# Second attention of a four-layer network: the projection of the step before stands between the first and the second turning

### What does this kernel compute?

```python
Q = query @ Wq.T + bq
K = key_value @ Wk.T + bk
V = key_value @ Wv.T + bv
# 16 heads of 32
scores = jnp.einsum('bhsd,bhtd->bhst', Q, K) * scale
attn = jax.nn.softmax(scores, axis=-1)
ctx = jnp.einsum('bhst,bhtd->bhsd', attn, V)
return ctx @ Wo.T + bo
```

### Which lines change?

In each step the call that projects the mix of step i-1 now stands behind turn 0 and ahead of turns 1 to 3; before, it stood behind all four. No operation is added or removed, and no wait is changed.

```diff
                 if i == 0:
                     pe.wait_ge(q_copied, 2)
-                for j in range(GH):
-                    turn(i, j)
+                turn(i, 0)
                 if i:
                     project(i - 1)
+                for j in range(1, GH):
+                    turn(i, j)
                 if query_of(i):
                     pe.wait_ge(pt_copied, i * GH + 4)
                     query(*query_of(i), bank_v)
```

### Where does the old version spend its time?

The page is one execution under the profiler, slowest core; times in us unless marked ns, Lnnn a source line. Parts: engine busy times, 40 slices in busy tenths (PEclk is TensorE's granted clock), DMA queues, the critical chain, the costliest instruction groups (busy, mean ns, idle before and its releaser), DMA issues. The chain is left out here.

```text
span 2645.3 us, 34842 instructions
## 1 busy us (share of the span) xinstructions
PE 2398.7 (91%) x10421; PEld 1413.4 (53%) x10422; DVE 992.7 (38%) x2413; ACT 656.1 (25%) x1456; POOL 463.8 (18%) x616
## 2 busy tenths in 40 slices
PE   7898999988888899998989999695999999789898
PEld 4344444453664566666546654253656665345476
DVE  5534353534334333334412224651222221612375
ACT  2344443530110433433101110110111111051221
POOL 6000000003122100000321114234111111700061
PEclk9999999988999899999889999777999999989999
DMA  9101010013774000000436664150544452561220
GB/s 371 68 1 33 0 33 0 0 33 112 254 227 126 28 17 5 13 13 23 139 102 203 197 194 118 48 160 25 162 131 152 157 170 71 155 211 43 83 84 28
DMA packets 151926, 263.88 MB, mean 100 GB/s; under 512 B 16406, under 2 KB 80510, under 8 KB 151325
## 3 DMA queue, kind: packets, MB, share of 16 engines
q1 hardware_dynamic: 117789, 186.08, 21.8%
q0 software_dynamic: 19072, 49.35, 6.5%
q10 hardware_dynamic: 14976, 27.27, 2.7%
HBM read 212.77 MB, written 49.88 MB: 99 GB/s over the span
## 5 line engine op out<-in xcount | busy, mean ns | idle before, releaser
L360 POOL DMA_INDIRECT slot_list<-token_ids,slots x64 | 62.0, 969 | 620.2 <-DVEq L546 601.3
L924 PE MATMUL bank<-f2r_wd,f2b_hT 128*128 (+1 forms) x300 | 137.2, 593 | 1.4 <-DVE f2b_hT L1028 1.4
L250 PE MATMUL bank<-ident,xn 112*128 112x112 f32 x256 | 59.3, 399 | 86.5 <-DVE xn L226 86.5
L905 PE MATMUL bank<-f2r_wg,f2b_xT 128*128 x400 | 128.9, 466 | 1.6 <-ACT f2b_xT L961 1.3
L905 PE MATMUL bank<-f2r_wu,f2b_xT 128*128 x400 | 126.5, 459 | 0.0
L1355 PE MATMUL bank<-l0a_vo,l0a_zT 128*112 128x512 f32 x256 | 115.5, 594 | 2.9 <-DVE l0a_zT L1513 2.9
L1325 PE MATMUL bank<-l_kvcT,xnT 128*112 128x375 f32 x256 | 98.4, 508 | 20.7 <-DVE l0a_qrT L1485 20.7
L1416 ACT ACTIVATE l0a_p<-l0a_p,l0a_low 112x375 f32<-112x375 f32 x128 | 77.1, 607 | 115.2 <-DVE l0a_low L1506 114.0
L1015 DVE TENSOR_TENSOR f2b_h<-bank,f2b_acted 128x352 f32<-128x352 f32 x50 | 26.2, 525 | 205.9 <-PE bank L905 205.9
L360 POOL DMA_INDIRECT slot_list<-token_ids,slots_in x32 | 31.2, 974 | 408.5 <-DVEq L546 399.3
L1496 DVE CUSTOM_DVE_ANT_0 l0a_p<-bank,xn 112x375 f32<-112x375 f32 x128 | 70.3, 549 | 83.5 <-PE bank L1327 83.3
(11 more groups left out here) (374 smaller groups left out, 4470.0 us busy)
## 6 DMA issues: line engine op xcount, KB each, us to landing
slot_rows<-zeros SPq DMA_DIRECT2D x2, 7424.0 KB
slot_rows<-f2b_y ACTq DMA_DIRECT2D x50, 256.0 KB, 3.7
f1r_wg<-in_l_wg SPq DMA_DIRECT2D x16, 704.0 KB, 4.6
f1r_wu<-in_l_wu SPq DMA_DIRECT2D x16, 704.0 KB, 6.4
f2r_wg<-in_l_wg SPq DMA_DIRECT2D x16, 704.0 KB, 4.4
f2r_wu<-in_l_wu SPq DMA_DIRECT2D x16, 704.0 KB, 6.2
xn<-in_l_w_ffn SPq DMA_DIRECT2D x11, 768.0 KB, 4.2
l_raw<-in_l_w_ffn SPq DMA_DIRECT2D x11, 768.0 KB, 4.2
```

The source lines that it names most:

```text
L250: mm = pe.transpose(s.bank[n % 4][:, k * TOK:(k + 1) * TOK], s.xn[:, n, k * 128:(k + 1) * 128], s.ident[0:TOK, 0:TOK])
L360: pool.indirect_dma_start(s.slot_list, bass.IndirectOffsetOnAxis(ap=slots[:, k, b:b + 1], axis=0), s.token_ids[:, b:b + 1], None, **bound) ...
L905: mm = pe.matmul(bank[:, 0:width], xT[:, v, k, :], w[:, bass.ds(at, 1), k, :].rearrange("p o f -> p (o f)"), start=(k == 0), stop=(k == KD ...
L924: mm = pe.matmul(bank_y[v][:, :], hT[0:fn, v, c, :], wd[0:fn, bass.ds(at, 1), c, :].rearrange("p o f -> p (o f)"), start=(c == 0), stop=(c ...
```

### What were the times without the change?

| what | value |
|---|---|
| time of the profiled execution | 2647.07 us |
| span of its trace | 2645.3 us |
| TensorE (PE) busy | 2398.7 us, 91% |
| VectorE (DVE) busy | 992.7 us, 38% |
| ScalarE (ACT) busy | 656.1 us, 25% |
| the turnings, L1689, all steps | 66.5 us busy, 17.9 us idle before them |
| the projections, L1715 (31 of the 32) | 31.8 us busy |
| the keys, L1656 | 86.0 us busy |

### What did the forecast say?

The prediction took TensorE's matmuls to bound the second attention, so only gaps could be won. 25 x 0.44 - 6 x 0.2 = 9.8 us saved gave 2638.5 us, 8 times in 10 between 2633 and 2645.

### What happened to the run time?

The edit hardly moved the run time (-0.39%).

The changed kernel took 2636.21 us, the median of five runs from 2633.51 to 2643.05, against 2646.59 us for the kernel before, five runs from 2644.77 to 2649.71. The ratio is 0.9961, 95% interval 0.9945 to 0.9977, so the change saves about 10 us, between 6 and 15.

The account below looks back on a forecast made before the run.

Parts of the forecast that it names:

- TensorE sets the pace and only gaps can be won: Second attention: a plain step takes 10.79 us, almost all TensorE matmuls, so only gaps between them can be won.
- Turn 1 moves 0.26 us, not 0.86: Plain step: with the 0.86 us projection behind turn 0, turn 1 starts at about 1075.33 instead of 1075.07, 0.26 later.
- The projection's inputs are ready long before: Projection behind turn 0: its inputs are ready long before, and VectorE's addition behind it only moves earlier; no size given.
- The copies of turns 1 and 2 move as much as turn 1, and 0.44 us are won per plain step: Pair of copies ends at about 1076.86 instead of 1076.60; keys start 0.44 us earlier in each of 25 plain steps.
- The six steps with a query lose 0.2 us: Query waits for the fourth copy, which comes 0.26 later with nothing covering the wait; each step grows about 0.2 us.
- Slower by the granted clock: Denser TensorE granted 0.95 instead of 1.00 adds some 18 us to the 360 us stage, about 2656 us; slower: 0.05.
- The total, 9.8 us forecast: Second attention: 25 plain steps winning 0.44 us each, less six query steps losing 0.2 us each, save 9.8 us.

### Why was the prediction right, and which term was off?

**The main cause.** Before, TensorE stood idle between the first and the second turning of each step (turn 0 and turn 1): turn 1 shares a bank with the values and waits for VectorE's bias copy, and right behind it turn 2 waits for ScalarE's first copy of a turned matrix, which comes only after all four exponentials. The projection, 0.86 us of matmuls whose inputs are ready early, now runs in that hole. A plain step, one without a query, went from 10.79 to 10.14 us. The cause is shown: with the projection cut to 8 of its 512 columns a plain step fell from 10.79 to 10.14 us in the old place but only from 10.14 to 10.05 in the new, so the same 504 columns cost 0.65 us there and cost 0.09 here. With the projection one turning later the gain was gone (10.73 us). With VectorE's addition behind the projection held back by 1.55 us nothing changed (10.14 us), so the gain doesn't come from the projection's early end.

**TensorE sets the pace and only gaps can be won: right.** The profile shows how small such a gap looks. The busy time of the engines from 900 to 1210 us (TensorE's first, the granted clock third from the end), before and then after:

```profile
900.00:1210.00 310.00, 294.85 (x2810) 207.74 (x2808) 120.85 (x218) 121.86 (x252) 0.00 (x0) 1.00 0.04 11
```

```profile
900.00:1210.00 310.00, 298.25 (x2935) 213.56 (x2932) 128.02 (x230) 123.25 (x260) 0.00 (x0) 1.00 0.04 11
```

TensorE was busy 95% and 96%, while the plain step became 6% shorter. The Trainium skill ("Perfetto Trace Analysis", section "Identifying the Most-Contended Engine") says that the busy share of matmuls is not a good measure of how close a kernel is to the engine's limit, because they are pipelined. On the share this trace agrees. What showed the gap was the distance of two starts: 0.91 us from turn 0 to turn 1, where two turnings without a wait between them start 0.33 apart (their six matmuls show 0.81 us, the three of one turning 0.48). The hole was thus 0.58 us, more than the 0.42 us of idle time beside the row.

**Turn 1 moves 0.26 us, not 0.86: right.** It moved from 0.91 to 1.18 us behind turn 0.

**The projection's inputs are ready long before: right.** In the kernel before, VectorE had written the mix at 1071.92, 4.7 us before the projection began at 1076.63; only its place in TensorE's program held it back. The Trainium skill ("PSUM — Partial Sum Buffer", section "Engine vs sequencer instructions") says that matmuls start and complete in program order; this trace agrees.

**The copies of turns 1 and 2 move as much as turn 1, and 0.44 us are won per plain step: this term was too small.** The step won 0.65 us. The sum shifted the whole chain behind turn 1 rigidly, but that chain held a second wait: before, turn 2 waited for the first copy, and its weights came 0.46 us behind turn 1's start. With turn 1 later the first copy is over in time, turn 2 follows in 0.33 us, the two copies start 0.52 us behind turn 1 instead of 0.58 and run closer (0.79 us for the pair instead of 0.95), and the pair ends 0.05 us later counted from turn 0, not 0.26. The keys then start 0.39 us behind turn 3, at 2.68 us, where the sum had them wait for their copy until 2.89. Over 24 steps the 0.21 us make 5 us. The sum counted 25 such steps, but the last has no keys behind its turnings: from its turn 0 to its mix it took 3.42 us before and 3.38 after.

**The six steps with a query lose 0.2 us: right.** They lost 0.16 (13.80 to 13.96), and with the projection back behind the turnings in these alone they took 13.81. The projection's last place covered the query's wait for the fourth copy.

**Slower by the granted clock: did not happen.** The prediction's way to slower was that a denser TensorE is granted less clock. From 900 to 1210 us the clock was granted at 1.00, the 2.4 GHz level, before and after, with TensorE 95% and 96% busy. Nor does the trace of the kernel before show less clock where TensorE is denser: from 1605 to 1825 us it was busy 75% of the time and the granted clock was 0.81.

**The total, 9.8 us forecast and 10.4 measured, is nearer than its parts, and that is luck.** The stage itself gave 14.1 us (351.2 to 337.1 from first to last keys), 4.3 more than forecast. The traced execution gave 2.6 us back ahead of the stage and 0.7 behind it, where no instruction changed. Two variants with the same plain steps came out at a larger gain: with the addition made late the kernel saved 16.5 us, with only the plain steps changed 18.0, and their first keys came at 879.6 and 879.2 us, against 885.9 in the changed kernel and 883.3 before. So what stands around the stage varies by several microseconds between programs and executions. The granted clock varies with it: its mean over the whole program was 0.942 to 0.944 in the five runs of the changed kernel and 0.944 to 0.947 in the eight of these two variants. Most of the 2.6 us arose in the first feed-forward blocks; the first and last matmuls of its gate, before and then after:

```profile
L905 PE MATMUL bank<-f0r_wg,f0b_xT x176: 379/379/791, 657.0 to 813.2; 128*128 x176
```

```profile
L905 PE MATMUL bank<-f0r_wg,f0b_xT x176: 379/379/791, 656.5 to 815.3; 128*128 x176
```

They took 156.2 and 158.8 us, and from 730 to 830 us the granted clock was 0.97 and 0.95. That stretch lies ahead of the stage, so the denser stage is not an obvious cause of the lower clock. Whether the changed program always runs a little slower there, or these executions did by chance, is open; it was not tried.

### What carries over to other kernels?

Look for holes by the distance between starts of neighbouring instructions on the engine that sets the pace, and move work that is ready early into the hole; then follow the chain behind it again, since a later start can swallow a second wait. Check what the moved work used to cover: here the query's wait, which asked for the old place in six of the 32 steps. A wait that a row names may only stand ahead of another: with turn 1 in another bank the bias wait was gone, and the hole moved one turning on with 0.59 us of it left.

### What was not expected?

The wait of turn 1 had been read as one for the bias copy in some steps and for the exponential in others, as the rows name them. With turn 1 put in the projection's bank and the projection left in its old place, turn 1 followed turn 0 at once (all 28 waits of the turnings from 900 to 1210 us stand with ScalarE's copies), so the exponential did not hold it. Yet the plain step won only 0.36 us of the hole (10.79 to 10.43), since turn 2 then waited 0.59 us for ScalarE's copy. The Trainium skill ("Perfetto Trace Analysis", section "Optimization Strategy") says that a gap that repeats on the engine that should be saturated can mean too little SBUF or PSUM for the next tile; this trace agrees in part, since 10.79 us became 10.43 with turn 1 in another PSUM bank, but 10.14 with the projection in the hole and the banks as they were.
